# Scale of the decode planes read from ScalarE registers, and one opening matmul per PSUM bank for K^T V

## The diff under test

The scale operand of every decode plane on ScalarE, a column of `sc8` (128x1, the same value in all partitions), becomes one of eight ScalarE registers, loaded once from row 0 of `sc8`; the bias stays a column. In the K^T V accumulation the first tile's matmuls carry the start flag only for the first head of each of the five banks, not for every head.

```diff
+        rsc = []
+
         act_at = [0, 0]
 
         def dec_act(scalar, upto):
...
                 scalar.activation(out[:], gi[k % 2][:].bitcast(BF16), AF.Abs, bias=bi8[:, p : p + 1],
-                                  scale=sc8[:, p : p + 1]).then_inc(s_pl, 1)
+                                  scale=rsc[p]).then_inc(s_pl, 1)
...
             for h4 in range(4):
                 h = 4 * j + h4
-                st, sp = t == 0, t == NT - 1
+                st, sp = t == 0 and h in (0, 3, 6, 9, 12), t == NT - 1
...
             def _(scalar):
+                for p in range(8):
+                    rsc.append(scalar.alloc_register(f"rsc{p}"))
                 scalar.wait_ge(s_lut, 16)
...
                 scalar.wait_ge(s_sc8, 1)
+                for p in range(8):
+                    scalar.reg_load(rsc[p], sc8[0:1, p : p + 1].bitcast(I32))
                 dec_act(scalar, 2)
```

## The computation

```python
# x: (2, 4096, 2048); 16 heads of 128; INTER = 5504; lut: 16 numbers
xn = layernorm(x)
Q, K, V = relu(xn Wq^T + bq) * decay, relu(xn Wk^T + bk) * decay, xn Wv^T + bv   # decay = exp(-pos / n)
KV   = einsum('bhnd,bhne->bhde', K, V)
Ksum = K.sum(axis=2)
Z    = 1 / (einsum('bhnd,bhd->bhn', Q, Ksum) + 1e-6)
attn = (einsum('bhnd,bhde->bhne', Q, KV) * Z) Wo^T + bo
wg, wu, wd = lut[gate_idx], lut[up_idx], lut[down_idx]
ffn  = (silu(xn wg^T) * (xn wu^T)) wd^T
y    = x + attn + ffn
```

## The kernel as it stood

| | |
|---|---|
| time, median of 3 runs | 2111.53 us (2111.09 to 2206.59) |
| profiled execution, time (span of its slowest core, core 3) | 2108.8 us |
| spans of the 8 cores | 2102.7 to 2108.8 us |
| granted TensorE clock, median of each die | 0.996, 0.996 of full speed |
| TensorE busy, first 100 us | 72.50 us |
| TensorE busy, 260 to 420 us of the span | 156.47 us |
| TensorE busy, 1500 to 1740 us | 240.00 us |
| TensorE busy, last 149 us (1960 to 2109) | 140.62 us |
| HBM traffic over the span | 156 GB/s |

### Profiler output for the unedited kernel

How to read it: one execution, slowest core, us unless ns; L and a number is a source line. 1 busy time by engine, 2 the same in 40 slices (tenths; PEclk the granted TensorE clock), 3 DMA queues, 4 the chain that set the end, 5 groups by cost and what they waited for, 6 DMA issues and landing times.

```text
span 2108.8 us, 30823 instructions; the slowest of 8 cores (2102.7 to 2108.8 us)
## 1 busy us (share of the span) xinstructions
PE 2058.0 (98%) x10049; PEld 952.3 (45%) x10049; DVE 1802.6 (85%) x2237; ACT 1938.7 (92%) x1166; POOL 166.6 (8%) x289
## 2 busy tenths in 40 slices
PE   5999999999999999999999999999999999999998
PEld 2444444444444444444444444444444444444443
DVE  4677888888889888898998899899898989999886
ACT  5799999999999999999999899999999999999895
POOL 1200000000000000001000000000001012111120
PEclk9999999999999999999999999999999999999999
DMA  9991144343344334339434445554555568688763
GB/s 209 202 208 71 62 120 121 100 122 109 120 128 132 93 118 120 120 120 182 118 112 149 150 151 159 144 166 143 164 149 156 159 204 226 210 212 227 213 178 98
DMA packets 150527, 313.49 MB, mean 149 GB/s; under 512 B 76386, under 2 KB 76514, under 8 KB 146146
## 3 DMA queue, kind: packets, MB, share of 16 engines
q1 hardware_dynamic: 110770, 176.25, 27.9%
q0 software_dynamic: 39600, 135.28, 25.7%
HBM read 253.82 MB, written 74.97 MB: 156 GB/s over the span
## 4 chain that ended last, share of the span: by engine, by line
PE 80%; DVEq 6%; DVE 5%; DMA 3%; ACT 3%; issue 3%; ACTq 0%; SPq 0%; POOL 0%; POOLq 0%
PE kvb L998 24%; PE pp L520 15%; PE pp L505 7%; PE kvb L1026 7%; PE ps_o L505 7%; PE pp L998 5%; DVEq L404 4%; PE pp L979 3%; PE pp L1026 3%; PE kvb L1012 2%; DVE wdec L405 2%; ACT pln L366 2%; PE ps_o L979 2%; PE ps_o L1026 1%; DMA wk_bf<-wk 1%
## 5 line engine op out<-in xcount | busy, mean ns | idle before, releaser
L366 ACT ACTIVATE pln<-gi,bi,sc 128x2048 uint16<-128x2048 bf16 x870 | 1764.4, 2086 | 106.0 <-DVE wdec L405 104.4
L405 DVE TENSOR_TENSOR wdec<-wdec,pln 128x2048 uint16<-128x2048 uint16 x903 | 1106.1, 1225 | 132.3 <-ACT pln L366 54.3
L998 PE MATMUL kvb<-xown,wring 128*128 128x512 bf16 x2304 | 506.7, 379 | 0.0
L520 PE MATMUL pp<-wv_bf,xmid 128*128 128x512 bf16 x1536 | 347.1, 379 | 12.8 <-ACT vbuf L543 12.4
L998 PEld LDWEIGHTS kvb<-xown,wring 128*128 128x128 bf16 x2304 | 223.8, 98 | 262.5
L520 PEld LDWEIGHTS pp<-wv_bf,xmid 128*128 128x128 bf16 x1536 | 149.2, 98 | 197.5 <-issue 20.6
L1026 PE MATMUL kvb<-w3r,hT 128*128 128x512 bf16 x820 | 201.0, 379 | 0.0
L337 POOL DMA_DIRECT2D gi<-gidx x110 | 62.9, 572 | 1582.5 <-ACT pln L366 1209.9
L505 PE MATMUL pp<-wk_bf,xmid 128*128 128x512 bf16 x768 | 173.5, 379 | 0.0
L505 PE MATMUL ps_o<-wk_bf,xmid 128*128 128x512 bf16 x768 | 173.5, 379 | 0.0
L1026 PEld LDWEIGHTS kvb<-w3r,hT 128*128 128x128 bf16 x820 | 80.2, 98 | 96.8
(11 more groups left out here) (115 smaller groups left out, 1486.9 us busy)
## 6 DMA issues: line engine op xcount, KB each, us to landing
gi<-gidx POOLq DMA_DIRECT2D x110, 512.0 KB, 4.2
wring<-wh SPq DMA_DIRECT2D x86, 512.0 KB, 3.7
wh<-wdec POOLq DMA_DIRECT2D x67, 512.0 KB, 4.1
xt<-xb SPq DMA_DIRECT2D x32, 1024.0 KB, 7.9
wh<-wdec SPq DMA_DIRECT2D x60, 512.0 KB, 4.1
w3r<-wh SPq DMA_DIRECT2D x41, 512.0 KB, 7.8
gi<-gidx SPq DMA_DIRECT2D x19, 512.0 KB, 7.5
wk_bf<-wk POOLq DMA_DIRECT2D x16, 512.0 KB, 32.0
```

The costliest lines, as they stand in the source:

```text
L366: scalar.activation(out[:], gi[k % 2][:].bitcast(BF16), AF.Abs, bias=bi8[:, p : p + 1], scale=sc8[:, p : p + 1]).then_inc(s_pl, 1)
L405: vector.tensor_tensor(wdec[k % 2][:], wdec[k % 2][:], pln[(7 * k + m) % NS][:], ALU.min).then_inc(s_mn, 1)
L520: i = tensor.matmul(pp[1][:], xT(t, dc), wv_bf[:, j, dc, :], start=(dc == 0), stop=(dc == DC - 1))
L998: i = tensor.matmul(bank[g % 6][:], wring[k % 3][:, dc * 128 : (dc + 1) * 128], xown[:, dc, h2 * 512 : (h2 + 1) * 512], start=(dc == 0), s ...
```

## Measured

Change in run time: -0.34%.

The changed kernel takes 2103.72 us (median of 7 runs, 2102.69 to 2108.26) against 2111.67 us before: a ratio of 0.9966, 95% interval 0.9954 to 0.9978. That is some 8 us less, 0.3%; the interval stands for 4.6 to 9.7 us. Three of the seven runs before were in a slower state, in which the cores of one die show a lower clock; the ratio compares the fast runs alone, whose medians are 2111.3 and 2103.7 us.

The account below looks back on a forecast made before the run. TensorE, busy 2058.0 of 2108.8 us, was taken as the bound. Of at most 22.1 us in two waits about 13 would return, less 1 for register loads: 2111.5 - 12 = 2099.5, about 2100 us, range 2089 to 2112.

Parts of the forecast that it names:

- TensorE as the bound: Whole kernel: TensorE is busy 2058.0 of 2108.8 us, so only part of its 50.8 us idle time can return.
- The price of a column operand: Decode planes on ScalarE: dropping the scale column saves 95 ns each, read off V eviction (677 ns) and Silu (582).
- the forecast 85: ScalarE over 891 planes: about 85 us less work, from 1938.7 to some 1854 us.
- The rival, a register that holds up the next plane: ScalarE's planes: lost preparation costs 250 ns each, 223 us in all, kernel about 2190 us; chance of slower 0.05.
- The eight register loads: Ahead of all planes, at the first normalized tiles: they can add a microsecond or two; 1 us was counted.
- the 10.5 us of waits for the first normalized tiles: TensorE's waits, said to lie ahead of all planes, where the register loads can add a little.
- The V evictions: TensorE waits 17.2 us for V evictions behind planes in ScalarE's list; earlier planes should take away most of it.
- The end: TensorE's 4.9 us wait for the last decoded tile hangs on VectorE's minima and may stay.

## Looking back

### Why the prediction was right, and which of its terms was off

**The main cause.** The kernel became some 8 us faster (ratio 0.9966), because each of 891 decode planes on ScalarE lasts 92 ns less (1994 ns against 2086). That is shown: with the scale column and the start flags as before, and the planes cut to 1938 of 2048 columns so that they last 1995 ns, the kernel took 2104.69 us, the same ratio of 0.9966; with the start flags alone it took 2112.01 us, ratio 1.0001. Each of the two comparisons is good to some 3 us. No more than 8 us came of it because TensorE is the bound, busy for 98% of the span before and after, and waited for the decode in two places only. The forecast was 2100 us in a range of 2089 to 2112 us. That range includes the time of no change at all, so the measured time alone bears out little of the working, and its terms are looked at one by one.

**TensorE as the bound: right.** The prediction capped the gain by TensorE's idle time of 50.8 us and expected no change by the 2% measure. The idle time fell to 2101.0 - 2056.4 = 44.6 us, 6.2 us of the 7.8 by which the profiled span shrank. The other 1.6 us are busy time, which the prediction took as fixed; 1.24 us of them are the last 32 matmuls of the profiled core before, which ran at a granted clock of 0.81 that no run ties to the change. The Q stage (110.8 us) and the gate and up stage (601.4 us) kept their lengths to a tenth of a microsecond, though ScalarE had less to do in them too.

**The price of a column operand: right.** It was read off two ScalarE instructions of one shape, 677 ns with a scale column and 582 ns without, as 95 ns; a plane lost 92. The Trainium skill says the same: in "ScalarE: Activation LUTs", section "What ACT_TABLE_LOAD costs", each per-partition pointer operand adds about 93 ns, and the trace agrees with 92. A register thus costs next to nothing more than no operand, if 95 ns is the price of the column; no run has a plane with a constant scale, which would show it. ScalarE's work fell by 74.6 us and not by the forecast 85, since a plane lost 92 ns and not 95, and since a busy time counts an overlap once: the durations of all of ScalarE's instructions add up to 98 us more than its busy time before and to 90 us more after.

**The rival, a register that holds up the next plane: did not happen.** It was priced at 250 ns a plane, 2190 us in all. The planes got shorter, and those that follow each other at once still overlap, by 95 ns on average (98 before). The 250 ns were a guess with no row behind it: all the overlap among planes that there was to lose came to 53 us, not 223.

**The eight register loads: on ScalarE as forecast, on the path not.** The forecast was a microsecond or two of the time. ScalarE's timeline after, core 0, at the first planes:

```profile
24.75 1.01 ACT L452 COPY xown<-kvb 128x1024 bf16<-128x1024 bf16 x1
27.55 2.00 ACT L368 ACTIVATE wdec<-gi,bi 128x2048 uint16<-128x2048 bf16 x1 [1.79 <-issue]
```

The 1.79 us that end in "issue" are the loads: before, the first plane followed the copy without a gap, and in the run with shorter minima, which loads nine registers, the gap is 2.10 us. TensorE waited for the transfer of the K weights until 32.38 us in any case, and its first V matmul came at 47.7 us (median of the cores), no later than the 48.2 us of before. The prediction also put the 10.5 us of waits for the first normalized tiles ahead of all planes; 8.5 us of them are, the other 2.0 come near 78 us, amid the planes, and are 2.0 us after as well.

**The V evictions: the term that was too large.** "Earlier planes should take away most of the first", of 17.2 us of V waits, said the prediction, and took about 13 us for the whole gain ahead of the loads. On the slowest core the V waits fell by 4.0 us, to 13.2; the median of the cores fell by 2.5, and the whole K and V stage by 3.2. The step passed over what the prediction itself named for the tail: ScalarE waits for VectorE's minima. It holds for the V evictions as well, because a plane needs a ring buffer that a minimum frees. Of the 74.6 us of work that ScalarE lost, 53.2 us came back as more waiting for minima. The runs bear it out: with a second 92 ns cut from the planes the kernel took 2098.86 us, another 4.9 us less, and with a like cut (88 ns) on VectorE's minima in its place 2094.22 us, 9.5 us less.

**The end: taken as open, and worth more than its wait.** The wait for the last decoded tile "may stay", said the prediction; it went from 4.9 to 2.7 us. The down stage, which ends the kernel, gained 3.1 us (median of the cores): 2.15 us of this wait, and the rest in the last 60 matmuls behind it, which took 14.7 us instead of 15.6 (medians). They lose clock behind the wait, and part of the 0.9 us is a granted clock of 0.81 that two cores show before and none after. With the minima cut the wait was 0.2 us and the 60 matmuls took 13.1 us. This term was undersized, and it made up for part of the one that was oversized.

**What stays open.** The K and V stage gained 3.2 us and its V waits 2.5 us in the medians. Part of the other 0.7 us can be clock: near 79 us, right behind a wait for a normalized tile, TensorE's granted clock stood at 0.50 for 3.4 us on five cores of eight before and on three after. Whether the change has to do with that, no run shows. These are stages of one execution each; the run with the start flags alone took 930.2 us for this stage, 2.9 us more than the kernel before, at the same time in all.

### What to carry to other kernels

Where two engines hand buffers to each other in a short ring, time taken off one of them turns mostly into its waiting for the other: look at what ended the idle time ahead of the late instruction, one step further back than the wait itself. Before a faster engine is priced, cap the gain by the idle time of the bounding engine, stage by stage; here two stages of four had none. A constant that is the same in all partitions need not be a column operand: in a register it made each decode plane on ScalarE 92 ns shorter.

### What the hardware showed that was not expected

A wait of TensorE costs more than its length once the clock falls behind it. The same 60 matmuls at the end, core by core: behind 4.88 to 5.36 us of standing still (the kernel before) 6 to 13 of them started 0.43 us apart instead of 0.22 us, on all 8 cores; behind 2.74 to 2.77 us (the changed kernel) 7 or 8 of them, on 7 of 8 cores; behind 2.24 to 2.29 us (planes cut, the scale column kept) 8 or 9, on 6 of 8 cores; behind 1.70 to 1.98 us (planes cut, with the registers) and behind 0.19 to 0.23 us (minima cut) none. The granted clock by stretch, after, core 0 (the columns: stretch, its length in us, busy us and instructions of TensorE, its weight loads, VectorE, ScalarE and GpSimd, clock, DMA share, GB/s), with the wait in the second:

```profile
2063.00:2073.00 10.00, 10.00 (x48) 4.52 (x47) 8.72 (x9) 9.94 (x6) 0.00 (x0) 1.00 0.47 107
2073.00:2083.00 10.00, 7.25 (x35) 3.16 (x33) 8.92 (x8) 7.79 (x4) 0.00 (x0) 1.00 0.00 0
2083.00:2089.00 6.00, 6.00 (x21) 2.39 (x20) 1.38 (x2) 0.00 (x0) 0.00 (x0) 0.72 0.11 44
2089.00:2099.00 10.00, 8.67 (x41) 3.72 (x38) 4.15 (x6) 0.00 (x0) 0.00 (x0) 1.00 0.41 157
```

The clock was 0.72 in the 6 us behind the wait, a mean of its two levels of 1.2 and 2.4 GHz, and 1.00 ahead of it and from 2089 us on. In the run with shorter minima the first 28 of these matmuls took 6.04 us (2075.81 to 2081.85), which serves as the full-speed length. So the kernel before paid on its slowest core 4.90 us of waiting and 7.65 - 6.04 = 1.61 us of slower matmuls for its last tile, and the changed kernel 2.75 and 7.73 - 6.04 = 1.69 us: the wait was nearly halved, the price in clock behind it was not.

A granted clock of 0.81, which is neither of the two levels, shows on two cores of one die in the last 10 us of the kernel before: there the last 32 matmuls took 8.31 us on core 3, against 7.07 us after. What brought it on, no run shows.
